# Attention over paged keys on one core: an output head behind the key transposes, and value copies ahead of a weight load

**Trace summary.** One profiled execution on the slowest core, in us unless ns is written; L12 is line 12 of the kernel. 1 busy time (PEld: TensorE's weight loads), 2 busy tenths in 40 slices (PEclk: granted clock), 3 DMA queues, 4 the chain that ended last, 5 costly groups with the idle time before them and its releaser, 6 DMA issues. The chain is left out here.

```text
span 2999.0 us, 86195 instructions
## 1 busy us (share of the span) xinstructions
PE 2710.9 (90%) x27500; PEld 1828.3 (61%) x27500; DVE 2099.8 (70%) x5517; ACT 2090.1 (70%) x5577; POOL 1226.5 (41%) x1737
## 2 busy tenths in 40 slices
PE   1778787799999999899999998999999899999997
PEld 1344443366666666566666666666666666666663
DVE  5666666577777777677777776777777677777764
ACT  4545545377777777677777776777777677777762
POOL 4010100244455555355544444444455445555422
PEclk7899898899999999999999999999999999999998
DMA  5546545633333343333333433333334333333324
GB/s 179 189 138 203 168 164 189 231 106 126 115 116 125 120 159 127 130 121 125 117 128 115 157 128 131 115 120 125 115 116 168 132 116 122 123 123 122 118 85 137
DMA packets 116658, 408.20 MB, mean 136 GB/s; under 512 B 16338, under 2 KB 41234, under 8 KB 83090
## 3 DMA queue, kind: packets, MB, share of 16 engines
q0 software_dynamic: 38720, 273.17, 26.6%
q1 hardware_dynamic: 77906, 134.63, 13.6%
HBM read 352.17 MB, written 47.19 MB: 133 GB/s over the span
## 5 line engine op out<-in xcount | busy, mean ns | idle before, releaser
L1171 DVE SCALAR_TENSOR_TENSOR PH<-SS,st,PH 128x544 f16<-128x544 f32 x512 | 474.0, 926 | 1.3 <-ACT PH L1105 1.2
L1158 DVE COPY SS<-SN 128x32 f32<-128x32 f32 x512 | 177.1, 346 | 420.9 <-PE bank L100 399.9
L98 PE MATMUL bank<-PT,KV 128*128 128x128 f16 x2048 | 372.4, 220 | 83.5 <-ACT PT L1112 60.4
L1105 ACT ACTIVATE PH<-SS,st 128x544 f16<-128x544 f32 x512 | 382.6, 747 | 81.2 <-DVE st L1167 81.1
L1063 ACT ACTIVATE SS<-SS,st 128x544 f32<-128x544 f32 x512 | 388.8, 759 | 0.1
L1159 DVE CUSTOM_DVE_ANT_0 SS<-bank,MK,mnew 128x512 f32<-128x512 f32 x512 | 380.6, 743 | 0.3 <-issue 0.3
L1111 ACT ACTIVATE PT<-bank 128x512 f32<-128x512 f32 x512 | 303.2, 592 | 101.2 <-PE bank L1319 101.0
L100 PE MATMUL bank<-PT,KV 128*128 128x128 f16 x2048 | 371.0, 220 | 0.0
L99 PE MATMUL bank<-PT,KV 128*128 128x128 f16 x2048 | 371.0, 220 | 0.0
L1318 PEld LDWEIGHTS bank<-ident,PH 128*128 128x128 f16 x4096 | 294.2, 98 | 125.0 <-issue 3.8
L1318 PE MATMUL bank<-ident,PH 128*128 128x128 f16 x4096 | 342.8, 220 | 1.5 <-DVE PH L1171 1.5
(11 more groups left out here) (279 smaller groups left out, 7607.2 us busy)
## 6 DMA issues: line engine op xcount, KB each, us to landing
bg_raw<-in_bulk SPq DMA_DIRECT2D x75, 512.0 KB, 4.1
w_split<-bg_split SPq DMA_DIRECT2D x80, 256.0 KB
W<-w_split SPq DMA_DIRECT2D x40, 512.0 KB, 6.4
kv_split<-bg_split SPq DMA_DIRECT2D x128, 128.0 KB
VN<-VH SPq DMA_DIRECT2D x256, 32.0 KB, 1.8
YT<-in_x SPq DMA_DIRECT2D x5, 1024.0 KB, 6.3
x_rows<-X SPq DMA_DIRECT2D x4, 1024.0 KB, 4.3
KV<-kv_split,ic POOLq DMA_INDIRECT x256, 5.9
```

What stands on the lines that cost most here:

```text
L98: pe.matmul(psum, left(0), right(0), start=first, stop=False, skip_group_check=True)
L1105: act.activation(PH[:, j % 2, 0, :], SS[:, j % 2, :], ACT.Copy, scale=st[:, j % 2, 4:5]).then_inc(s["ph_hi"], 1)
L1171: dve.scalar_tensor_tensor(PH[:, j % 2, 1, :], SS[:, j % 2, :], st[:, j % 2, 4:5], PH[:, j % 2, 0, :], ALU.mult, ALU.subtract).then_inc(s[ ...
```

**Starting point.**

| what | value |
|---|---|
| time, median of 3 | 2998.46 us (2997.15 to 3001.97) |
| profiled execution, its time | 3000.74 us |
| profiled execution, its span | 2999.0 us |
| TensorE busy (matmuls) | 2710.9 us, 90% |
| VectorE, ScalarE busy | 2099.8 us, 2090.1 us, 70% each |
| GpSimd busy | 1226.5 us, 41% |
| value copies `VN<-VH` | 256 of 32 KB |
| weight loads `W<-w_split` | 40 of 512 KB |

**Reference program.**

```python
q = _rope(_rmsnorm(x @ Wq.T, q_norm_w), pos)      # 32 heads of 128
k = _rope(_rmsnorm(x @ Wk.T, k_norm_w), pos)      # 8 heads of 128
v = x @ Wv.T
k_all = jnp.concatenate([k_cache[block_table].reshape(bsz, 512, 8, 128), k], axis=1)
v_all = jnp.concatenate([v_cache[block_table].reshape(bsz, 512, 8, 128), v], axis=1)
scores = jnp.einsum('bqhd,bkhd->bhqk', q, k_all) * SCALE      # 4 query heads share a key head
scores = jnp.where(valid[:, None, None, :], scores, -1e+30)
o = jnp.einsum('bhqk,bkhd->bqhd', jax.nn.softmax(scores), v_all)
o = o.reshape(bsz, seqlen, HQ * D) @ Wo.T
```

**Change tried.** In step 6 of a round the second of two output heads (head 4) is issued after the key transposes, not ahead of the products of the new keys. At a change of weights SyncE issues the value copies of sequences 0, 1 and 2 for the second round of the new pair ahead of the wait for `wo_mm` and the four loads of output weights, and that of sequence 3 behind them, as before.

```diff
                     for b in range(BT):
                         new_values(hp * NT + NT, b, False)
                         copy_values(0, b)
-                    sp.wait_ge(s["wo_mm"], hp * NT + NT)
-                    load_w(hp + 1, WO_RANGE, "wo_in")
                     for b in range(BT):
+                        if b == BT - 1:
+                            sp.wait_ge(s["wo_mm"], hp * NT + NT)
+                            load_w(hp + 1, WO_RANGE, "wo_in")
                         new_values(hp * NT + (NT + 1), b, False)
                         copy_values(1, b)
...
                     if j == 6 and not first:
-                        write_out(n - 1, WO_HEADS[j])
+                        write_out(n - 1, WO_HEADS[j][:1])
                     if j == 6 and not last:
                         slot(n, j, n + 1)
...
                     if not (last and j >= J - 3):
                         turn_keys(m + 3, n if j < J - 3 else n + 1, (j + 3) % J)
+                    if j == 6 and not first:
+                        write_out(n - 1, WO_HEADS[j][1:])
                     if j in (4, 5, 7) and not first:
                         write_out(n - 1, WO_HEADS[j])
```

**Predicted.** TensorE was taken to bound the attention stage, busy 39.11 of 40 us. From 2998.5 us, 31.5 for the copies (waits and slow clock) and 10 for the head were subtracted, giving 2957 us, range 2942 to 2972.

**After the run.** The kernel now needs 1.6% less time.

The changed kernel took 2952.18 us (median of 6 runs, 2950.43 to 2954.93) against 2998.88 us for the kernel before (median of 6 as well, 2997.15 to 3001.97): a ratio of 0.9844, interval 0.9831 to 0.9857, 46.7 us less. The forecast was 2957 us, with 2942 to 2972 as its range.

The account below looks back on a forecast made before the run.

Parts of the forecast that it names:

- The main cause: At the three changes of weights: TensorE waits once each for a value copy, 23.1 us together, which should go.
- the copies: At the changes of weights: three value copies ahead of the output weights win 31.5 us, waits and slow clock together.
- slow clock: After each value-copy wait: TensorE runs 5.6 us at granted clock 0.50, losing 2.8 us, 8.4 us in all.
- The queue: SyncE's order: all four copies stand behind output weights that wait for the previous round's last output product; 23.1 us of waits.
- The head: Step 6: the moved output head fills the 0.41 us probability wait, products start 0.28 us earlier; 0.04 to 0.19 us a round.
- the likely value: Output head over 62 rounds: 10 us taken from a span of 2.5 to 12 us.
- The slower case: Attention stage: 0.37 us new waiting in 62 rounds, weights delay the first output head; about 3021 us, slower given 2%.

**Why the prediction was right, and where its sums were small.**

**The main cause.** TensorE, which limits the attention stage (busy in over 97 of 100 us of its ordinary rounds), stood still at each of the three changes of weights for 8.4, 7.5 and 7.2 us, because a 32 KB value copy was issued behind four 512 KB loads of output weights: the four copies behind the loads of the second change landed in a median of 8.2 us, where such copies take 1.8. With only the first copy issued ahead of these loads, and nothing else changed, the kernel took 2968.1 us against 2999.83 us. The prediction named this wait, and that nothing new would take its place: the weights and the fourth copy, which come later than before relative to TensorE's work, were waited for nowhere. At the first change the loads of the changed kernel landed in a median of 7.3 us, and the first product with the new weights started 20.75 us after their issue.

**Its size.** A gain of 41.5 us was forecast in all and 46.7 measured. For the copies 31.5 us were forecast, 23.1 of waits and 8.4 of slow clock; the three rounds were together 32.5 us longer than ordinary ones. The clock was taken from the second change alone. The granted clock was 0.50, the lower of its two levels (1.2 of 2.4 GHz), from 1221.3 to about 1225.4 us after the first wait, from 1806.5 to about 1812.5 after the second and from 2390.1 to about 2396.1 after the third: 16.1 us, half of which, 8.0 us, is lost. So 23.1 + 8.0 makes 31.1 of the 32.5 us: the clock was sized a little large, and 1.4 us that no row assigns are what the sum left out. The clock had fallen within each wait, after TensorE had stood still for some us, and it came back while TensorE worked. In the changed kernel it stood at 1.00 throughout around each change (1200 to 1245, 1770 to 1815 and 2344 to 2389 us). That TensorE's clock is gated to 1.2 GHz when the engine idles is also what the Trainium skill states, in "TensorE: Matmul & The Clock Gate", section "What's actually happening"; the trace agrees with 0.50 after waits of 7.2 to 8.4 us.

**The queue.** The prediction put the late copy down to SyncE's order, which held the copy back until the last output product. The rows say more: issued as late as it was at the second change, at 1797.21, the copy would by an estimate still have come in time at 1799.01 if it had landed in the usual 1.8 us, as TensorE began to wait at 1799.00. What cost the 7.46 us was its place behind 2 MB of weights; in the changed kernel the fourth copy, still issued right behind them, landed in 8.7 us at the first change and 9.2 at the second, and nothing waited for it. Whether the order within the queue or the load on the DMA engines made it slow is not shown: a gather that GpSimd issued at 1795.69, on another queue, landed in 9.1 us where such gathers take a median of 5.9, and no run put the copy on another queue. Nor did a run move the copy ahead of the loads alone and leave it behind the wait for the last output product; that the loads and not this wait made it late rests on the estimate. The Trainium skill ("DMA: Bandwidth & Descriptors", section "Queues, rings and completion order") states that on each DMA engine the descriptors of a ring are consumed in ring order; the landing of 8.2 us behind the weights beside 1.8 us elsewhere agrees with that, without ruling out the load.

**The head.** For the second of two output heads, issued behind the key transposes and not ahead of the products of new keys, 0.04 to 0.19 us a round were forecast, with 10 us in all as the likely value. Measured were 35.81 - 35.60 = 0.21 us a round, 13 us over 62 rounds: just above the span of the forecast. With the head moved alone the kernel took 2983.59 us against 2999.83 us. The mechanism was as forecast. The products of the new keys start as soon as the queries are written, 0.29 us earlier (0.28 forecast), not the head's 0.65 us, and the head then fills the wait for the probabilities, which was 0.41 us. The likely value was sized small because the case was left open in which the last transpose must run to its end before the head starts. It need not: the transposes start at 2018.47 and the head at 2018.92, 0.45 us later, where their row is 0.61 us long. Of the 0.21 us, 0.29 come from the earlier start, 0.10 are lost on the way to the weighing of the values, and 0.02 come from the weighing itself, which takes 0.83 us where it took 0.85. With both heads moved behind the transposes the kernel took 2993.26 us: TensorE's waits for the queries grew from 12.5 to 43.3 us over the stage, and there was no wait left for the other head to fill.

**The slower case** that was named (about 3021 us), in which the probabilities still end the wait and the weights hold up the first output head, did not come: after the moved head no wait stands in the row of the weighing, and no weight load has a row among the waits of the attention stage.

**What to carry to other kernels.**

A small transfer that the limiting engine wants soon belongs ahead of a large one on the same queue, as far as its data are ready; one copy of 32 KB put ahead of four loads of 512 KB gave 31.7 us here. To find such a case, look for the same copy's landing time in a quiet stretch and in the busy one. Price such a wait with the clock behind it; here it added about 8 us to 23.1. Work moved from one place to another on the limiting engine gains the wait that it fills less the wait that it uncovers, so find both in the trace before moving it, and stop when the wait is filled: with the other head moved too, TensorE waited 30.8 us more.

**What the runs showed that was not expected.**

TensorE can lose 0.39 us in every round with the same instructions. With the copies alone reordered, the profiled execution had rounds of 36.20 us. With one copy ahead, which leaves TensorE the same instructions, they were 35.81 us. TensorE's waits with the copies alone reordered, between 1950 and 2310 us, ten rounds, show pauses in which the engine waited for nothing that the profile knows ("issue"), of 0.46 and 0.2 us a round, in the steps 5 and 4 of a round:

```profile
PEld bank L1319 <- issue: 4.6, 10, 0.5
...
PEld bank L98 <- issue: 2.1, 10, 0.2
```

With one copy ahead, as in the kernel before, the same ten rounds had one pause each, elsewhere:

```profile
PEld bank L1388 <- issue: 2.7, 10, 0.3
```

0.46 + 0.20 - 0.27 = 0.39 us, times 62 rounds 24 us, near the 23.0 us between the spans of the two (2989.3 and 2966.3 us). It came and went from round to round with the head alone moved (rounds of 35.3 to 36.0 us, those at the changes of weights apart) and with both heads moved. What sets it is open: no run here isolates it, and the medians of the experiments can hold some of it.
